# Three input loads of a row pair moved from SyncE's queue to ScalarE's, in the first of two attention layers

**Profiler page.** The page is one execution under the profiler, slowest core; times in us unless marked ns, Lnnn a source line. Parts: engine busy times, 40 slices in busy tenths (PEclk is TensorE's granted clock), DMA queues, the critical chain, the costliest instruction groups (busy, mean ns, idle before and its releaser), DMA issues.

```text
span 4620.8 us, 139524 instructions
## 1 busy us (share of the span) xinstructions
PE 4236.2 (92%) x39172; PEld 3126.1 (68%) x39172; DVE 3924.8 (85%) x12527; ACT 3576.1 (77%) x11400; POOL 2479.0 (54%) x2207
## 2 busy tenths in 40 slices
PE   4548999999999999999999979999999999999999
PEld 0005666666666666666666668888888888888887
DVE  7777888888888888888888868888888888888888
ACT  3436777777777777777777768888888888888887
POOL 3006777777777777777777733333333333333333
PEclk7778999999999999999999989999999999999999
DMA  9885666666666666666666634444444444444443
GB/s 338 332 308 165 204 202 206 208 209 202 207 205 202 208 204 208 204 204 209 205 206 202 199 99 105 106 106 108 104 106 106 107 104 106 106 107 105 105 106 93
DMA packets 780178, 787.33 MB, mean 170 GB/s; under 512 B 108272, under 2 KB 607344, under 8 KB 780144
## 3 DMA queue, kind: packets, MB, share of 16 engines
q1 hardware_dynamic: 780144, 786.93, 55.4%
HBM read 443.75 MB, written 208.67 MB: 141 GB/s over the span
## 4 chain that ended last, share of the span: by engine, by line
PE 46%; DVE 21%; issue 16%; ACT 7%; POOL 4%; DMA 3%; SPq 2%; DVEq 1%; ACTq 0%; POOLq 0%
PE ps L760 11%; PE ps L662 9%; DVE prod L1068 7%; DVE ps L1050 6%; PE ps L678 5%; PE ps L622 5%; ACT p_sb L859 4%; PE ps L808 4%; PE ps L796 4%; DVE qk_sb L1110 4%; POOL og_sb L477 3%; PE ps L737 3%; DVE nmax L1050 2%; DVE gr_sb L1076 1%; DMA p_sb<-in_ln_b_dram 1%
## 5 line engine op out<-in xcount | busy, mean ns | idle before, releaser
L1050 DVE CUSTOM_DVE_ANT_0 ps<-ps,nbias 128x256 f32<-128x256 f32 x4096 | 1638.0, 447 | 288.9 <-PE ps L622 219.2
L859 ACT ACTIVATE p_sb<-ps,nmax 128x256 f32<-128x256 f32 x2048 | 952.7, 485 | 309.1 <-DVE nmax L1050 309.0
L848 ACT ACTIVATE p_sb<-ps,nmax 128x256 f32<-128x256 f32 x2048 | 962.2, 481 | 243.7 <-DVE nmax L1050 236.2
L1068 DVE STREAM_TRANSPOSE prod<-p_sb 128x256 f32<-128x256 f32 x1024 | 599.3, 624 | 55.5 <-ACT p_sb L859 50.0
L477 POOL TENSOR_TENSOR og_sb<-gr_sb,prod 128x512 f32<-128x512 f32 x256 | 325.7, 1272 | 546.2 <-DMA prod<-sums_dram 507.1
L662 PE MATMUL ps<-ident_sb,p_sb 128*128 128x128 f32 x4096 | 615.0, 273 | 0.0
L1050 DVE DVE_READ_ACCUMULATOR2_ANT nmax<- 128x1 f32 x4096 | 576.3, 141 | 0.0
L1110 DVE SCALAR_TENSOR_TENSOR qk_sb<-ps,qk_sb 128x512 f16<-128x512 f32 x768 | 506.8, 688 | 16.4 <-ACT qk_sb L891 9.8
L527 POOL TENSOR_TENSOR ya<-ya,mean_r 128x512 f32<-128x512 f32 x128 | 164.4, 1284 | 635.0 <-DMA ya<-x_dram 629.3
L652 PE MATMUL ps<-pT_sb,v_sb 128*64 128x256 f32 x4096 | 499.0, 385 | 4.1 <-DVE x L1143 1.2
L662 PEld LDWEIGHTS ps<-ident_sb,p_sb 128*128 128x128 f32 x4096 | 479.9, 141 | 12.3 <-ACT p_sb L848 0.4
(11 more groups left out here) (144 smaller groups left out, 9338.6 us busy)
## 6 DMA issues: line engine op xcount, KB each, us to landing
turned_dram<-prod SPq DMA_DIRECT2D x512, 256.0 KB, 2.8
pT_sb<-turned_dram SPq DMA_DIRECT2D x512, 256.0 KB, 3.0
stacked<-qk_sb SPq DMA_DIRECT2D x2048, 64.0 KB, 2.0
prod<-sums_dram SPq DMA_DIRECT2D x512, 128.0 KB, 3.0
x_in<-in_x_dram SPq DMA_DIRECT2D x128, 256.0 KB, 3.0
w_in<-in_ln_w_dram SPq DMA_DIRECT2D x128, 256.0 KB, 3.6
b_in<-in_ln_b_dram SPq DMA_DIRECT2D x128, 256.0 KB, 4.4
x_dram<-x SPq DMA_DIRECT2D x128, 256.0 KB, 3.8
```

What stands on the lines that cost most here:

```text
L848: nc.scalar.activation(p_sb[:, h % 4, t, :], psS[h % 2][:, t, :], ACT.Exp, bias=nmax[:, par, 2 * h + t:2 * h + t + 1], scale=-1.0, accum_o ...
L859: nc.scalar.activation(p_sb[:, h, t, :], psS0[h][:, t, :], ACT.Exp, bias=nmax[:, par, 2 * h + t:2 * h + t + 1], scale=-1.0, accum_out=rsum ...
L1050: last = v.tensor_tensor_reduce(bank[:, t, :], bank[:, t, :], nbias[:, h, t, :], 1.0, BIG, ALU.add, ALU.min, nmax[:, par, 2 * h + t:2 * h ...
L1068: last = v.transpose(blocks[:, h, :, t, :].rearrange("p (i u) j -> p i u j", u=JT), p_sb[:, h, t, :].rearrange("p (u j i) -> p i u j", u=J ...
```

**Old kernel.**

| | us |
|---|---|
| median of 3 runs | 4634.3 (4630.88 to 4635.26) |
| the profiled execution | 4622.98 |
| its span | 4620.8 |
| PE busy in the span | 4236.2 (92%) |
| DVE busy | 3924.8 (85%) |
| ACT busy | 3576.1 (77%) |
| POOL busy | 2479.0 (54%) |

**Reference program.**

```
x = x + L0(group_norm(x))                 # 128 channels, 256 rows, 256 columns
# L0: 4 heads of 64
x = (x - mean(x)) * rsqrt(var(x) + 1e-5) * ln_w + ln_b    # mean and var of the whole array
q, k, v = proj(wq), proj(wk), proj(wv)    # 256 x 128 each, for every position
g = sigmoid(proj(wg_w) + wg_b)
bias = einsum('hc,bcij->bhij', wb, x)     # the same for all rows
scores = einsum('bhcij,bhcik->bhijk', q, k) / sqrt(64) + bias[:, :, None]
o = g * einsum('bhijk,bhcik->bhcij', softmax(scores), v)
return einsum('oc,bcij->boij', wrep_w, o) + wrep_b
x = x + L1(group_norm(x))                 # 8 heads of 32, not touched
```

**Change tried.** The three loads of a pair, with the wait before them, leave SyncE's row and are issued by ScalarE at the end of its row, behind the copies of keys and queries, in the same (second) row of a pair. SyncE keeps the loads of pairs 0 and 1 and all other transfers. ScalarE's loop now ends one block of four rows earlier and SyncE's one later, since the last loads are left out by a test on the row number, which is only possible outside the loop.

```diff
 (SyncE)
                 if cur:
                     load_turned(r, 0, k % 2, b * 2 + k // 2)
                     load_turned(r, 1, k % 2, b * 2 + k // 2)
-                if nxt and k % 2 == 1 and not (isinstance(b, int) and b * 2 + k // 2 + 3 >= NP):
-                    load_pair(b * 2 + k // 2 + 3, (k // 2 + 1) % 2)
                 if cur:
                     store_sums(r, k % 2)
 ...
-            each_row(sp, H, 4, row0, tail=2)
+            each_row(sp, H, 4, row0)
             store_pair(NP - 1, 1)
 (ScalarE)
             def row0(b, k, prv, cur, nxt):
                 r = b * 4 + k
                 par = (k + 1) % 2
+                def load_pair(p, par):
+                    wait(act, S0["res"], p - 1)
+                    act.dma_start(x_in[:, par], x_p[p]).then_inc(c_loaded[par], 16)
+                    act.dma_start(w_in[:, par], w_p[p]).then_inc(c_loaded[par], 16)
+                    act.dma_start(b_in[:, par], b_p[p]).then_inc(c_loaded[par], 16)
+
 ...
                 if nxt and not (isinstance(r, int) and r + 2 >= H):
                     high_keys(r + 2, k % 2)
                     high_queries(r + 2, k % 2)
-
-            each_row(act, H, 4, row0)
+                if nxt and k % 2 == 1 and not (isinstance(b, int) and b * 2 + k // 2 + 3 >= NP):
+                    load_pair(b * 2 + k // 2 + 3, (k // 2 + 1) % 2)
+
+            each_row(act, H, 4, row0, tail=2)
```

**Forecast.** The prediction took TensorE to set the first layer's pace, with waits for normalised outputs. Removing up to 156 us of wait, less 45 us given back, nets about 110 us: 4525 us, range 4478 to 4605.

**Outcome.** Change in run time: -1.3%.

| | before | changed |
|---|---|---|
| median of 4 runs, us | 4634.78 (4630.88 to 4636.0) | 4576.21 (4571.8 to 4578.89) |
| ratio | 1 | 0.9874, interval 0.9857 to 0.9891 |
| profiled execution, us | 4622.98 | 4574.71 |
| span, us | 4620.8 | 4572.7 |
| PE busy in the span | 92% | 93% |

What follows compares the result with a forecast made beforehand.

Steps and rivals of the forecast that it cites:

- The wait at the outputs sets the pace in every second row: First layer: TensorE, the pacing engine, waits for normalised outputs in rows with loads; 156.1 us idle over the kernel.
- The loads cost 1.6 us behind the store, and hold its issue back by half of three slots: SyncE's row with loads: 1.6 us behind the sums' store plus half of 1.5 us issue delay, together some 2 us.
- The whole wait goes: TensorE's wait for normalised outputs: some 2 us saved against a wait of 1.2, so up to 156 us vanish.
- Two things give back 0.3 to 0.4 us per pair, 45 us in all: ScalarE's three issues, and 768 KB moving beside the spreading and turned blocks, cost 45 us over 128 pairs.
- ScalarE's issue mostly fits its waits: ScalarE's row end: three issues, about 1.4 us, mostly fit its 2.5 us wait per pair for VectorE's maxima.
- The sum: Whole kernel: up to 156 us of wait removed, 45 us given back, net about 110 us.
- The way to the other side, late turned blocks and late exponentials: Shared DMA engines delay turned blocks over a microsecond per pair, ScalarE's issue delays exponentials: 4680 us; chance of slower 0.07.

**Why the prediction had the direction right and the size too large.**

**The main cause.** The kernel became faster because the sums of a row no longer stand behind 768 KB of loads in one queue: from the store of the sums to their spreading it took 2.02 us and no longer 4.18 in the pairs shown (medians 2.03 and 3.85), and TensorE's wait for the normalised outputs fell from 156.1 to 63.8 us. The bytes made that wait. With the loads cut to an eighth of their bytes, but left where they were ahead of the sums in SyncE's queue, it was 3.5 us and the kernel took 0.964 of its time.

**It was the moment and the order, not the second queue by itself.** With SyncE issuing the same loads at the end of its row, in the old queue, the ratio was 0.983, against 0.987 for the change. A second issuer with a queue of its own is worth something all the same: with ScalarE issuing them at nearly that moment, behind the first exponential of the next row, the ratio was 0.974. Both times the wait for the sums was about 4 us; the wait for the turned blocks was 82.4 us in the one queue and 29.6 in two. What made this 1% is open. In the rows from 1500 to 1800 us the loads went out 2.1 us after the spreading in the one queue and 1.7 to 2.0 in two, and SyncE, with three issues fewer, issued the next load of turned blocks 2.1 to 2.5 us after the spreading in place of 3.7 to 4.3. Whether SyncE's issue time or the bytes ahead in its queue cost more there, no run separates.

**The landing of the spreading goes with the moment of the loads.** With full loads, the sooner the first of them was issued after the spreading, the longer the longest landing: 5.3 us at about 0.6 us (the change), 5.0 at 0.7 to 0.8 (the same with each load in two halves), 4.1 at 1.5 (SyncE's queue) and at 1.7 to 2.0 (ScalarE's), 3.6 at 2.1 (SyncE's). No run issued them at 0.6 us in SyncE's queue, so whether one queue's order would protect the spreading there is open.

**Step by step.**

- *The wait at the outputs sets the pace in every second row:* right. TensorE's idle time ahead of two groups, the projection of the outputs and the product with the values, follows the time through all but one of the runs (us, whole span, whatever ended it; change in time is the ratio on 4634 us; the one left out, with six half loads, waits elsewhere and stands below):

| loads | ratio | idle, outputs | idle, values | sum against before | time against before |
|---|---|---|---|---|---|
| SyncE, ahead of the sums (before) | 1 | 156.3 | 4.1 | | |
| SyncE, behind the spreading | 1.0013 | 2.9 | 163.7 | +6 | +6 |
| ScalarE, end of row (the change) | 0.9874 | 64.2 | 30.1 | -66 | -58 |
| SyncE, end of row | 0.9828 | 4.3 | 86.7 | -69 | -80 |
| ScalarE, in the next row | 0.9737 | 3.5 | 36.7 | -120 | -122 |
| ScalarE, end of row, an eighth | 0.9661 | 3.6 | 4.6 | -152 | -157 |
| SyncE, ahead of the sums, an eighth | 0.9641 | 3.5 | 4.8 | -152 | -166 |

- *The loads cost 1.6 us behind the store, and hold its issue back by half of three slots:* the first term held. With only the bytes of the loads cut, store to spreading fell from 4.18 to 2.27 us in the rows shown, 1.9 us. The second was not needed: in that kernel the three slots stayed ahead of the sums and the wait was gone. What they add beside full loads no run shows.
- *The whole wait goes:* wrong, and this is where the forecast lost its size. ScalarE issues the loads 0.55 us after SyncE issues the spreading, and the two run beside each other: from issue to GpSimd's start the spreading took 5.62 us where it had taken 3.80. 63.8 us of wait were left. With ScalarE's loads about 1.4 us later against the spreading, those 63.8 us went to 3.5.
- *Two things give back 0.3 to 0.4 us per pair, 45 us in all:* too small a term. The traffic of the loads cost TensorE 63.8 us at the sums, plus 26 us more than before ahead of the product with the values (30.1 less 4.1), 90 us in all, or 0.7 us per pair. For most of the 26 us the profile names no releaser. The likeliest is the second load of turned blocks, held in that row until its store had landed (4.91 us for the pair of issues): with ScalarE's loads a little later the trace names it for 29.6 us. In the change itself this is not shown.
- *ScalarE's issue mostly fits its waits:* right. It leaves a gap of 1.55 us, and TensorE waits 0.3 us in the whole kernel for exponentials at the first transposition. With an eighth of the bytes and the same three issues the ratio was 0.966, against 0.964 for SyncE issuing such loads ahead of the sums. The margin is narrow: six half loads made the gap 3.04 us, the wait 166.6 us and the ratio 1.009. Some 30 us of that loss are not in TensorE's idle time ahead of these groups, and stay open.
- *The sum:* 92 us of wait removed, less 26 ahead of the values, leaves 66 where 110 were forecast. The span fell by 48; another 10 us are more busy time of TensorE in the trace and 7 a longer wait in the pass before the first layer, which the change does not touch.
- *The way to the other side, late turned blocks and late exponentials:* both waits are real, each in another kernel. Loads behind the spreading in SyncE's own queue, ahead of a store of turned blocks, delayed these by enough to take the whole gain back (1.001), and doubled issues did it by the exponentials (1.009). The change itself met little of either.

The Trainium skill says on the page "DMA: Bandwidth & Descriptors", section "Issuing engines are not separate DMA queues", that transfers issued by ScalarE, SyncE or GpSimd all run on the same 16 DMA engines and interleave. The trace agrees: loads in ScalarE's queue raised the longest landing of the spreading in SyncE's queue from 3.4 to 5.3 us.

**What to carry to other kernels.**

When a small transfer that an engine waits for is late, look at what was issued just ahead of it, and count the bytes and not only the issue slots. Moving big loads to another queue frees what stood behind them but makes them run beside whatever is in flight then, so put their issue where the next urgent transfer has mostly landed; here about 1.4 us later was worth another 1.4%. In one queue what stands behind the loads pays, so the same move within a queue may bring more than the second queue did (0.983 at the end of SyncE's row, against 0.987), or nothing (1.001 right behind the spreading).

**What the runs showed of the hardware that was not expected.**

Three issues at the end of ScalarE's row took 1.4 to 1.6 us out of its stream whether the loads had 256 KB or 32 KB each (gaps of 1.55 and 1.42 us), and six of 128 KB took 3.04: here the price went by the number of transfers, not by their bytes. A transfer already issued is not safe from loads issued 0.55 us later in another queue: the spreading landed up to 5.3 us after issue. With the loads 1.5 us behind it in the same queue, or 1.7 to 2.0 us behind it in the other, it landed in 4.1 us at the most: the runs show an effect of the moment, and leave open one of the queue.
